# One decoder layer on one core: new lists of turns and PSUM banks, one activation table set, and two x buffers instead of a copy

## The edit

Each of the five ORDER strings and nearly all of BANKS are replaced. ScalarE is told once, at its start, to load the table set natural_log_exp_and_others. The copy to x_res is gone: x_tok becomes two buffers, used by elements in turn, and the residual sum is written in place into the buffer that x came in. The load of the next x waits for x1 of the element before the current one, no longer for the copy and the transposes of the current one.

```diff
@@ -31,37 +31,37 @@
 ORDER = {
     "tensor": (
-        "bbaabcbbbacbcabaaaabcbcaabaacccbacaabcccabbabbcabacabaccbbbcbbaabaacaaaaacaccaaabcaaaaacaacacaccaccacacacacacb"
...
+        "acbcbbaacabbabbbaccabbacabcbbaaaabbaababcababcbcbcbbabbaabbbcbbbbbcabbbbbbabbbaccacccacaaacaacccaacacbaaacaaaa"
...
     "scalar": (
-        "bcbcbbaaaabbbbbaaccbcbacabbccbbaaccaaabcacabbbacbbccaaaabbaaaabaaaabacbcbbaaacaacaacccccaaccacbbccacaabaaabcac"
...
+        "caaabcbbbaaabcbbaacbbccbbabbcabaaababbbbcaaabacbaabcbabbcbcbcbbabaccbabaacbbccbbbbbbcbbacbbcbaaabaccabaacaccac"
...
 BANKS = {
-    "v": "12", "turn": "2313330120220230", "ctx": "13", "x1": "02", "gate_t": "3", "decay": "20", "h": "3121",
...
+    "v": "32", "turn": "2322213123011203", "ctx": "22", "x1": "33", "gate_t": "0", "decay": "10", "h": "1203",
...
@@ -139,8 +139,7 @@
     bo_s = sb("bo_s", [P, D])
     minus_half = sb("minus_half", [P, 8])
 
-    x_tok = sb("x_tok", [P, TT, D])
-    x_res = sb("x_res", [P, TT, D])
+    x_tok = [sb(f"x_tok{i}", [P, TT, D]) for i in range(2)]
     x_t = halves("x_t", [P, KT, T])
     qk = sb("qk", [P, 2 * QUADS, T])
     v_a = sb("v_a", [P, TT, D])
@@ -154,7 +153,7 @@
     p_t = sb("p_t", [P, 4, CAUSAL])
     qk_rot = sb("qk_rot", [P, 2, T])
     att_t = x_t
-    y_a = x_res
+    y_a = x_tok
     x1 = sb("x1", [P, TT, D])
 
     ctx1 = sb("ctx1", [P, TT, HX, DX + 1])
@@ -218,8 +217,8 @@
     stage_hi, stage_split, tables_ready, half_ready = count("stage_hi"), count("stage_split"), count("tables_ready"), count("half_ready")
     filled, act_emptied, dve_emptied = count("bank_filled"), count("bank_emptied_by_act"), count("bank_emptied_by_dve")
 
-    x_loaded, ctx_loaded = count("x_loaded", 16), count("ctx_loaded", 32)
-    x_kept, x_hi = count("x_kept"), count("x_hi", TT)
+    x_loaded, ctx_loaded = [count(f"x_loaded{i}", 16) for i in range(2)], count("ctx_loaded", 32)
+    x_hi = count("x_hi", TT)
     shuffled, sin_scaled, roped = (count(n, QUADS) for n in ("qk_shuffled", "qk_sin_scaled", "qk_roped"))
     scored, maxed, exped = count("scored", QUADS), count("maxed", PAIRS), count("exped", PAIRS)
     p_recip, r_widened, r_spread, att_hi, att_lo = (count(n, QUADS) for n in ("p_recip", "r_widened", "r_spread", "att_hi", "att_lo"))
@@ -523,15 +522,15 @@
         sp = Port(engine)
 
         def load_x(b):
-            engine.dma_start(x_tok, x[b].rearrange("(t p) n -> p t n", p=P)).then_inc(x_loaded.sem, 16)
+            engine.dma_start(x_tok[b % 2], x[b].rearrange("(t p) n -> p t n", p=P)).then_inc(x_loaded[b % 2].sem, 16)
 
         def stage_a(b):
             for _ in range(3):
                 yield
             yield
             if b + 1 < NB:
-                sp.wait_ge(*x_kept(b))
-                sp.wait_ge(*full[("x", TT - 1), b])
+                if b:
+                    sp.wait_ge(*x1_made(b - 1))
                 load_x(b + 1)
             for _ in range(QUADS * 4 + TT * 3 + 5 + QUADS * 20 + TT * 2 + 1):
                 yield
@@ -600,8 +599,8 @@
                 yield
 
         def stage_a(b):
-            pe.wait_ge(*x_loaded(b))
-            yield from transposed(b, "x", x_tok)
+            pe.wait_ge(*x_loaded[b % 2](b // 2))
+            yield from transposed(b, "x", x_tok[b % 2])
 
             def rotary(u):
                 o = bank[("qk", u), b]
@@ -932,10 +931,6 @@
             return nc.scalar.activation(o, i, f, **kw)
 
         def stage_a(b):
-            act.wait_ge(*x_loaded(b))
-            if b:
-                act.wait_ge(*x1_made(b - 1))
-            nc.scalar.copy(x_res, x_tok).then_inc(x_kept.sem)
             for t in range(TT):
                 yield
                 act.wait_ge(*full[("x", t), b])
@@ -1164,6 +1159,7 @@
             nc.scalar.dma_start(out[b].rearrange("(t p) n -> p t n", p=P), y_out).then_inc(out_stored.sem, 16)
             yield
 
+        nc.scalar.preload_act_table_set("natural_log_exp_and_others")
         for n, (src, dst) in enumerate(pieces):
             act.wait_ge(*staged[n % len(stages)](n // len(stages)))
             if n < Q_PIECES:
@@ -1276,11 +1272,11 @@
             for t in range(TT):
                 yield
                 dve.wait_ge(*full[("out", t), b])
-                v.tensor_tensor(y_a[:, t, :], bank[("out", t), b], x_res[:, t, :], ALU.add).then_inc(dve_emptied.sem)
+                v.tensor_tensor(y_a[b % 2][:, t, :], bank[("out", t), b], x_tok[b % 2][:, t, :], ALU.add).then_inc(dve_emptied.sem)
                 yield
             for t in range(TT):
                 dve.wait_ge(*empty[("out", t), b])
-                stats(b, "a", y_a, t)
+                stats(b, "a", y_a[b % 2], t)
             aggr(b, "a")
             yield
             dve.wait_ge(*ln_rstd["a"](b))
@@ -1289,7 +1285,7 @@
                 dve.wait_ge(*full[("x1", TT - 1), b - 1])
                 dve.wait_ge(*y_b_made(b - 1))
             for t in range(TT):
-                m = v.tensor_scalar(x1[:, t, :], y_a[:, t, :], ln["a"][1][:, t, 0:1], ln["a"][2][:, t, 0:1], ALU.subtract, ALU.mult)
+                m = v.tensor_scalar(x1[:, t, :], y_a[b % 2][:, t, :], ln["a"][1][:, t, 0:1], ln["a"][2][:, t, 0:1], ALU.subtract, ALU.mult)
             m.then_inc(x1_made.sem)
             yield
 
```

More of the change, by code:

```diff
@@ L33 @@
     "tensor": (
-        "bbaabcbbbacbcabaaaabcbcaabaacccbacaabcccabbabbcabacabaccbbbcbbaabaacaaaaacaccaaabcaaaaacaacacaccaccacacacacacb"
-        "caaaaacacccccaaaabbabaacbaacbbcbaccbcabaacababbbbbccacaaacacaaaaaabcccaaccccaaaaaaaabaaaaaaabaaabaaaaaaaaabaaa"
-        "baaacbab"
+        "acbcbbaacabbabbbaccabbacabcbbaaaabbaababcababcbcbcbbabbaabbbcbbbbbcabbbbbbabbbaccacccacaaacaacccaacacbaaacaaaa"
+        "ccccacbcacaaacccacccaabccaaacaccaaacccaacaaabcaacacaaaabaacaacacaaaaacabaaaaaacaaaacacaaaaacaacaaaaaaaacabaaaa"
@@ L37 @@
+        "aaaabaaa"
     ),
     "scalar": (
-        "bcbcbbaaaabbbbbaaccbcbacabbccbbaaccaaabcacabbbacbbccaaaabbaaaabaaaabacbcbbaaacaacaacccccaaccacbbccacaabaaabcac"
-        "acabcaacaaaaaccaabcacaacccccaaaacabccbcaaababcbbbabcaaababcccaaaaacaaaaaaaabcaaabaaabaaaccabcaaaaacaabaaaacaab"
-        "aacaaaaa"
+        "caaabcbbbaaabcbbaacbbccbbabbcabaaababbbbcaaabacbaabcbabbcbcbcbbabaccbabaacbbccbbbbbbcbbacbbcbaaabaccabaacaccac"
+        "ccaacaacaccaccaacaccacaccacaaacaaaccaaaaaacaaacccaccaaaaaccaaaacaaaacaaaaaaaaacaaabaaaacaaabaabaaacaacacaaaaaa"
@@ L42 @@
+        "aaaaacaa"
     ),
     "vector": (
-        "acbcabababccbaacaacbabbbcbbcbaabbcacbcaababaacbbbaaaaaacabcccacaacaaaacacaaabcccaaaaaaccbcaccacaaacbcaacccccca"
-        "cacccaaaabcaaacbccbaaaabbbaaabbbcbabbbcabcaaabaaabbacbbcbcccbaaacacabaacabcaaacabaaacacaaaaaaaaaaaaaaaaabaaaaa"
-        "bcaaaaaa"
+        "abaaababbbcccbccaacbcbaabbacbbaabbbcbababacabbabbbabaabbbcaabbbbbbbbbcaabbbbcbabbbccbabbacccccccacaacbbccaaaac"
+        "acaaccaccaaaccacccaaacccacaacaccaaaacaacaaacacaaacaccaaacabcaacaaaaaacaacaaaaaaacaaaacaacaaaaaaaaaaaaacaaaaaaa"
@@ L47 @@
+        "caaaaaaa"
     ),
     "gpsimd": (
-        "abbaabaabacbabaccbcabcabccabacaabbcacbbcbaacacbacbbbacbcaacbabbcaaabbaaacccbabaaacaaaccabaaaabbabcccaaccccaaab"
-        "abaaaaabacaccaccbacbacaaccaacaabaabcaacbaaaacaabaaaaaacacbaaabaaaaaaaccaccaabacbacbccbaaaccbcaabaaacccabaaabaa"
-        "aaaaacaa"
+        "bbcabaabaabccabaacbcabbbbbccacabbcababcababaccbbcbbababababcababbabbccacabababbccccccbbaababcaacbaabaacabbccba"
+        "aacbbcbcaaaacaaaaaacaaaaaaaaacaaacaaaaccccaaccaaaacacabacaacaacaaacaacaaacaacacaaaaabaaaacccaaaaacaccacabcaaac"
@@ L52 @@
+        "aaacaaaa"
     ),
     "sync": (
-        "accaaccabaabacbabbcaaacacabcbbaccacacacbabaababccaabaaccacbaaaaaaaaacbccaacbbbbccacacbcbcbcaccaaacbacaaaaaabcb"
-        "cccababaaaabbccaaaabacaabcaaccaaaaaacaacbaccacababbabaaabbaaaaacaabbcbcaaabcbbabaabcaaccacaaaaaacaabaaacaaaaac"
-        "ababbaac"
+        "cccbbbbacabaaaaaabccbaaccaaaaaaaaaaacaaabababacacacaacabaabaacbbcabcccaacbaaacaaaccacaaaacaaabaaaaabbcbccccaaa"
+        "aabcacacaaabaacaacaabcbaabbccaacaacabbaaabcccccabbaaaabcbbbaacacaaaccababbaaaaaabbbcbcaabccbacbcbbacacaababccc"
@@ L57 @@
+        "abaacaaa"
     ),
```

## What the kernel has to compute

```python
# x, ctx: (32, 256, 512) float32
x = layernorm(x + attn(x, Wqkv, Wout))            # 16 heads of 32, rope, causal window of 256, softmax
x = layernorm(x + xattn(x, ctx, ctx, ...))        # 4 mLSTM heads: gates with exp and log_sigmoid, decay matrix
x = layernorm(x + ffn(x, Wq, Wk, Wv, Wr, Wo, ...))  # router picks 4 of 16 heads of 64, then softmax attention
```

## The kernel as it stood

| | |
|---|---|
| median of 3 runs | 2789.17 us (2787.59 to 2791.32) |
| the profiled execution | 2792.06 us, span 2790.3 us |
| TensorE matmul (PE) busy | 2405.9 us, 86% of the span |
| VectorE (DVE) busy | 1885.4 us, 68% |
| ScalarE (ACT) busy | 1545.5 us, 55% |
| GpSimd (POOL) busy | 695.6 us, 25% |
| mean granted clock of TensorE | 0.952 |
| chain of waits: PE, DVE, issue, ACT, POOL | 41%, 20%, 13%, 11%, 7% |

### Its profile

The page is one execution under the profiler, slowest core; times in us unless marked ns, Lnnn a source line. Parts: engine busy times, 40 slices in busy tenths (PEclk is TensorE's granted clock), DMA queues, the critical chain, the costliest instruction groups (busy, mean ns, idle before and its releaser), DMA issues.

```text
span 2790.3 us, 52824 instructions
## 1 busy us (share of the span) xinstructions
PE 2405.9 (86%) x19200; PEld 1936.7 (69%) x19200; DVE 1885.4 (68%) x4590; ACT 1545.5 (55%) x4682; POOL 695.6 (25%) x1065
## 2 busy tenths in 40 slices
PE   4888989899888988899888888888998888898974
PEld 3676777777777777677777777777777777677753
DVE  4567777677777666776667777666777666777653
ACT  3555565555556655555555556555556655556532
POOL 0122222222222222222222222222232222222221
PEclk9989999999999999999999999999999999999976
DMA  3011111111101111101111101111101111101111
GB/s 104 8 39 46 30 36 36 42 43 47 46 24 31 47 39 46 47 24 31 46 39 46 47 24 31 47 39 46 46 24 39 39 39 47 46 24 39 31 31 38
DMA packets 267460, 109.68 MB, mean 39 GB/s; under 512 B 215234, under 2 KB 248258, under 8 KB 267202
## 3 DMA queue, kind: packets, MB, share of 16 engines
q1 hardware_dynamic: 258498, 89.54, 13.0%
q10 hardware_dynamic: 8704, 16.78, 1.6%
HBM read 89.51 MB, written 16.78 MB: 38 GB/s over the span
## 4 chain that ended last, share of the span: by engine, by line
PE 41%; DVE 20%; issue 13%; ACT 11%; POOL 7%; SPq 4%; DMA 4%; DVEq 0%; POOLq 0%; ACTq 0%
PE ps_g L582 32%; PE ps_g L590 6%; ACT p_a L932 4%; DMA p_all<-in_L_ffn_Wq 3%; ACT w_sel_hi L1096 3%; POOL qk_rot L1561 3%; DVE qk L1216 3%; PE ps_s L582 3%; POOL p_all L1648 3%; SPq L555 2%; SPq L558 2%; DVE x_res L1279 2%; ACT L932 1%; DVE ln_stat_c L1186 1%; DVE ln_stat_a L1186 1%
## 5 line engine op out<-in xcount | busy, mean ns | idle before, releaser
L932 ACT ACTIVATE p_a<-ps_s,neg_max 128x128 f32<-128x128 f32 (+1 forms) x1024 | 416.2, 434 | 4.2 <-DVE neg_max L1223 2.9
L1561 POOL TENSOR_TENSOR qk_rot<-qk_rot,const 128x512 f32<-128x512 f32 x128 | 164.4, 1284 | 773.9 <-DVE qk_rot L1209 773.9
L582 PE MATMUL ps_g<-x_t_hi,wqkv_hi 128*128 128x256 f32 x1024 | 296.2, 289 | 2.0 <-DVE x_t_lo L1199 1.9
L582 PE MATMUL ps_g<-x_t_lo,wqkv_hi 128*128 128x256 f32 x1024 | 285.7, 279 | 0.0
L582 PE MATMUL ps_g<-x_t_hi,wqkv_lo 128*128 128x256 f32 x1024 | 285.5, 279 | 0.0
L1223 DVE TENSOR_REDUCE neg_max<-ps_s 128x2 f32<-128x256 f32 (+1 forms) x512 | 255.2, 544 | 37.1 <-PE ps_s L582 36.8
L590 PE MATMUL ps_g<-const,p_a 128*128 128x128 f32 x1536 | 242.8, 286 | 25.5 <-ACT p_t L987 22.4
L987 ACT COPY p_t<-ps_g 128x384 f32<-128x384 f32 x256 | 119.6, 480 | 205.6 <-PE ps_g L590 203.7
L590 PEld LDWEIGHTS ps_g<-const,p_a 128*128 128x128 f32 x1536 | 176.8, 145 | 78.3 <-ACT p_t L987 31.2
L932 ACT ACTIVATION_READ_ACCUMULATOR p_a<-ps_s,neg_max 128x1 f32 x1024 | 224.1, 219 | 0.0
L1648 POOL TENSOR_SCALAR p_all<-p_all,f_rec,g_bc 128x256 f32<-128x256 f32 x256 | 140.4, 559 | 305.0 <-DVE f_rec L1462 305.0
(11 more groups left out here) (205 smaller groups left out, 6450.1 us busy)
## 6 DMA issues: line engine op xcount, KB each, us to landing
x_tok<-in_x SPq DMA_DIRECT2D x32, 512.0 KB, 3.7
ctx<-in_ctx SPq DMA_DIRECT2D x64, 256.0 KB, 3.5
p_all<-in_L_ffn_Wq SPq DMA_DIRECT2D x128, 128.0 KB, 2.6
pt_all<-in_L_ffn_Wk SPq DMA_DIRECT2D x128, 128.0 KB, 3.0
y_out<-in_L_ffn_Wv SPq DMA_DIRECT2D x128, 128.0 KB, 3.1
out<-y_out ACTq DMA_DIRECT2D x32, 512.0 KB, 2.8
x<-in_L_attn_Wqkv SPq DMA_DIRECT2D x2, 512.0 KB, 7.5
p_all<-in_L_attn_Wqkv SPq DMA_DIRECT2D x1, 512.0 KB, 4.1
```

What stands on the lines that cost most here:

```text
L582: return nc.tensor.matmul(o, l, r, start=first, stop=last)
L932: return nc.scalar.activation(o, i, f, **kw)
L1561: g.tensor_tensor(qk_rot, qk_rot, c["sin"].unsqueeze(1).to_broadcast([P, 2, T]), ALU.mult).then_inc(sin_scaled.sem)
```

## On the chip

The kernel now needs 6.9% less time.

The kernel after takes 2596.93 us (median, 2590.67 to 2597.39) against 2788.38 us (2786.84 to 2791.32): a ratio of 0.9307, with 0.9291 to 0.9323 as its 95% interval, so 191 us less. The profiled execution took 2597.26 us, its span is 2595.5 us.

What follows compares the result with a forecast made beforehand. The prediction took TensorE to bound the kernel in its middle, with some 10 us a step of idle time to win. It summed 2789 - 41 - 27 = 2721, say 2720 us, with 2660 to 2785 as the range.

Steps and rivals of the forecast that it cites:

- 41 + 27 = 68 us: Forecast gain: 41 us from one table load a step, 27 us credited to the new lists' effect on two TensorE waits.
- The stall at the v_a copy: TensorE's wait for the v_a copy, 2.5 us a step, taken as long enough to yield the table load's 1.28 us.
- The load of x: Load of x, now waiting for x1 of the element before; claimed to keep most of a step to land.
- the load on the path: Table load after the first w_sel_hi cast, before stage a's exponentials; removing 1.28 us in 32 steps gives 41 us.
- the second table load: The other of two table loads removed from each step; taken to lie in slack and counted as nothing.
- The credit for the lists: ScalarE's work moved around the gather: two fifths, 27 us, of 68 us left in the v_a and w_sel_lo waits.

## Looking back

### Why the prediction was wrong

The time came out 63 us below the lower bound of the range. The direction was right, the size was not: 41 + 27 = 68 us were forecast and 191 came.

**The main cause of the 191 us.** The parts of the change need each other, and the prediction priced them one by one. The new lists of turns let the next element's stage a start before the current element's layer norm is done, and the new lists pay only when x has two buffers. The new lists and banks alone took 2882.4 us, 94 more than the kernel before; with the table set 2793.5; with the x buffers 2708.2; with both 2596.9. The old lists with both took 2703.5, and 2688.8 with one weight cast moved in ScalarE's list: 100 of the 191 us. The other 92 came only with the new lists and banks. So the three parts are worth far more together than one by one: given the other two, the lists give 107 us, the table set 111, the x buffers 197. In the kernel with the new lists alone, ScalarE waited 5.27 us at the copy to x_res until x1 of the element before was made, and TensorE stood still 5.43 us behind it; in the kernel after, ScalarE casts the next x 2.8 us before x1 is begun. These runs show what the missing buffer costs; that the early start by itself yields the 92 us is inferred from the waits that went, and no run shows it alone.

**What held.** TensorE bounds the middle, and over half of what was won there was its idle time: it fell from 8.9 to 5.3 us a step. The stall at the v_a copy was the right place to look: with only the first weight cast moved behind the exponentials, and the v_a copy ahead of the other two casts, the old kernel took 2706.1 us. The load of x landed in time: 3.7 us from issue to landing, and TensorE's list of waits has none for it. Two table loads a step did go (64 in all), and the cast from p_all no longer waits for the gather.

**The step that failed first: the copy counted as slack.** The prediction took the copy to x_res to lie in slack and put nothing down for it. By its 1.06 us on its own engine that looks right. But the copy also waits for x1 of the element before, and the prediction left that wait out. That wait is an ordering rule for ScalarE's whole list: whatever stands behind it cannot start before x1. In the old lists ScalarE idled 0.1 us in 1,000 ahead of the copy; in the new lists the single buffer with its copy and wait costs 197 us (2793.5 against 2596.9, both with the table set).

**The second: the granted clock was left out of the sum.** The matmuls were taken as fixed at 73 us a step. They took 74.3 before and 71.4 after, which is 2.9 us a step out of 6.5, and the prediction held none of it. Most of it is the clock, which fell toward its lower level of 1.2 GHz behind stalls of the kernel before and does not from 1,000 to 1,600 us of the kernel after: there the low clock (each window of 4 us times what its clock lacks to 1.00, for those under 0.95) adds up to 22.0 us before and to 0 after. The kernel with the old lists, one moved cast, the table set and the two buffers had no low clock in that stretch either, and its matmuls took 72.2 us a step there, against 74.8 before and 71.8 after; so an estimated 2.5 of those 3.0 us are the clock's. Faster matmuls are also most of why the old lists with the table set and the x buffers gained 85 us where the load on the path is worth 41: their time fell from 74.3 to 73.3 us a step, some 35 us in 32 steps.

**The third: the second table load counted as slack.** With the table loads put back into the kernel after, it took 2708.2 us. Both loads, 1.28 us each, are then in the chain of waits around the first v_a copy, and the clock is at 0.50 to 0.63 behind them. They cost 111 us, where the second was priced at nothing: it was not in the old kernel's chain and is in this one. The Trainium skill (ScalarE: Activation LUTs, "Table sets: the hidden batching unit") names natural_log_exp_and_others as the set that holds both exp and ln, and the trace of the kernel after agrees: one load in the whole run in place of 65.

**The credit for the lists was too small.** Two fifths of what was left in two waits, 27 us, was a judgement; given both other parts the lists give 107 us. The prediction counted only the waits at v_a and w_sel_lo. In a step, TensorE's wait for v_a fell from 2.5 to 0.6 us, and those for w_sel_lo (0.9), r_g (1.2) and x1 (0.9) left the list; new ones of 0.7 for an exponential of stage a and 0.5 for a p_t copy came in. The old lists with one moved weight cast and both other parts, in which the v_a stall is gone, still stand 92 us above the kernel after. TensorE's waits for r_g (14.1 us in 12 steps) and for x1 ahead of its transposes (10.5) stay in that kernel and are not in the list of the kernel after.

**What stays open.** Which turns of the five lists give those 92 us, and whether the new banks have a share in it, was not tried; lists and banks were always changed together. Nor were the table set and the x buffers tried one at a time with the old lists.

### What to carry to other kernels

Price an instruction by what it waits for as well as by its duration: a copy of 1 us that waits for the end of the previous element here closed off the orders in which the next element starts early. A new order of turns, a removed dependency and a removed fixed cost have to be judged together; here the order alone was a loss, and each other part was worth 111 to 197 us once the order used it. When the bounding engine's stalls go away, look at its granted clock as well: an estimated third of a step's gain here was the same matmuls at a higher clock.

### What the runs showed of the hardware

A stall of TensorE can be paid twice. In the kernel before, a wait of 2.54 us for the v_a copy was followed by 4 us at a granted clock of 0.59, a wait of 1.19 us for r_g lies in a window at 0.81 with 0.76 in the next, and in the kernel with the table loads put back, 4 us with TensorE busy 2.10 us were followed by 12 us at 0.63, 0.50 and 0.59. Not every stall did it: in the kernel after, a window of 4 us with TensorE busy only 2.23 us (1,090 to 1,094 us) was followed by full clock, and with one weight cast moved in the old lists the wait of 1.2 us for r_g stood in every step, yet only two stretches of 600 us had a low clock.

A table load cost ScalarE its 1.28 us and no more: in the kernel with the new lists alone the load at 1047.27 us ends at 1048.55 and the next activation begins at 1048.57. The Trainium skill (ScalarE: Activation LUTs, "What ACT_TABLE_LOAD costs") states 1,283 ns for the load, which agrees with the 1,283 ns here, and a drain of 1,380 ns on top; no gap of that length shows beside the loads of this case, so the measured 1.28 us is what counts here.
